# Middle phase of a three-phase layer: tokens transposed by DMA in place of TensorE, and a new order of the statistics, the normalising and the softmax in a step

**Profile.** The page is one execution under the profiler, slowest core; times in us unless marked ns, Lnnn a source line. Parts: engine busy times, 40 slices in busy tenths (PEclk is TensorE's granted clock), DMA queues, the critical chain, the costliest instruction groups (busy, mean ns, idle before and its releaser), DMA issues. The chain is left out here.

```text
span 1949.1 us, 50920 instructions
## 1 busy us (share of the span) xinstructions
PE 1800.0 (92%) x21934; PEld 1092.3 (56%) x21934; DVE 1218.0 (62%) x2547; ACT 770.6 (40%) x1258; POOL 409.5 (21%) x473
## 2 busy tenths in 40 slices
PE   5999999999946899999999958999999999999999
PEld 2666666666633566666666635555555555555554
DVE  5777777777746767666676637555555555555554
ACT  3454555545324545454545414323222222222221
POOL 3566656565431000010101000000000000000000
PEclk9999999999858999999999987999999999999999
DMA  3112121211140112121211024222222222222210
GB/s 106 57 43 76 46 73 46 73 61 42 36 140 17 34 37 64 34 66 34 66 34 50 18 90 125 65 66 68 69 67 69 67 68 77 81 67 65 65 33 33
DMA packets 142058, 118.29 MB, mean 61 GB/s; under 512 B 78883, under 2 KB 141350, under 8 KB 141862
## 3 DMA queue, kind: packets, MB, share of 16 engines
q1 hardware_dynamic: 141862, 115.40, 19.4%
HBM read 65.04 MB, written 37.75 MB: 53 GB/s over the span
## 5 line engine op out<-in xcount | busy, mean ns | idle before, releaser
L898 ACT ACTIVATE mlp_act<-mlp_u_ps,mlp_u_bias,mlp_u_scale 128x512 f32<-128x512 f32 x192 | 149.3, 777 | 500.7 <-PE mlp_u_ps L1075 500.7
L977 DVE TENSOR_SCALAR mlp_act_high<-mlp_act,mlp_act_scale 128x512 f16<-128x512 f32 x192 | 93.2, 486 | 337.4 <-ACT mlp_act L898 297.1
L1092 PE MATMUL mlp_y_ps<-mlp_w_high,mlp_act_high 128*128 128x384 f16 x768 | 250.4, 326 | 1.0 <-DVE mlp_w_low L969 1.0
L1094 PE MATMUL mlp_y_ps<-mlp_w_high,mlp_act_low 128*128 128x384 f16 x768 | 250.4, 326 | 0.0
L1093 PE MATMUL mlp_y_ps<-mlp_w_low,mlp_act_high 128*128 128x384 f16 x768 | 250.4, 326 | 0.0
L1073 PE MATMUL mlp_u_ps<-mlp_zT_high,mlp_w_high 128*128 128x512 f16 x576 | 219.4, 381 | 5.6 <-DVE mlp_w_low L1050 5.6
L1074 PE MATMUL mlp_u_ps<-mlp_zT_low,mlp_w_high 128*128 128x512 f16 x576 | 219.3, 381 | 0.0
L1075 PE MATMUL mlp_u_ps<-mlp_zT_high,mlp_w_low 128*128 128x512 f16 x576 | 219.3, 381 | 0.0
L979 DVE SCALAR_TENSOR_TENSOR mlp_act_low<-mlp_act,mlp_act_scale,mlp_act_high 128x512 f16<-128x512 f32 x192 | 144.2, 751 | 6.9
L851 POOL TENSOR_SCALAR mlp_minus_mean<-mlp_mean_var 128x4 f32<-128x4 f32 x16 | 3.7, 234 | 640.6 <-DVE mlp_mean_var L942 640.6
L278 POOL TENSOR_TENSOR gnn_scores<-gnn_scores,gnn_row_max 128x768 f32<-128x768 f32 x64 | 94.3, 1474 | 167.9 <-DVE gnn_row_max L477 167.9
(11 more groups left out here) (337 smaller groups left out, 4819.2 us busy)
## 6 DMA issues: line engine op xcount, KB each, us to landing
gnn_x_in<-in_x_dram SPq DMA_DIRECT2D x16, 768.0 KB, 4.6
x_dram<-gnn_x_out SPq DMA_DIRECT2D x16, 768.0 KB, 4.7
mix_x_in<-x_dram SPq DMA_DIRECT2D x16, 768.0 KB, 6.1
h_dram<-mix_h_out SPq DMA_DIRECT2D x16, 768.0 KB, 4.3
mlp_h_in<-h_dram SPq DMA_DIRECT2D x16, 768.0 KB, 4.8
mlp_x_in<-x_dram SPq DMA_DIRECT2D x16, 768.0 KB, 6.3
out_dram<-mlp_out SPq DMA_DIRECT2D x16, 768.0 KB, 3.6
mlp_w_staging<-in_L_ffn_W_dram SPq DMA_DIRECT2D x6, 768.0 KB, 8.7
```

The lines of the kernel that those rows point to most:

```text
L898: s_.activation(act32[:, c % 2, :], u_ps[c % BANKS][:], ACT.Gelu, bias=ubias[:, c:c + 1], scale=us[:, 0:1]).then_inc(gelu_done, 1)
L1092: mm(y, ah[:, c % RING, tk], w2h[:, c, :], start=c == 0, stop=False)
L1094: last = mm(y, al[:, c % RING, tk], w2h[:, c, :], start=False, stop=c == FC - 1)
```

**Old kernel.**

| | before |
|---|---|
| median of 3 runs | 1947.14 us |
| profiled execution | 1950.85 us, span 1949.1 us |
| mean granted TensorE clock | 0.967 |
| TensorE busy, whole span | 1800.0 us (92%) |
| VectorE / ScalarE busy | 1218.0 us / 770.6 us |
| 770 to 1104 us (ten steps of the middle phase): TensorE busy | 312.27 us of 334.00 |
| the same: VectorE / ScalarE busy, granted clock, DMA share | 225.31 us / 165.94 us, 1.00, 0.14 |

**Computes.**

```python
h0 = layernorm(x)                       # LN without weights
normed = LN(h0, g1, b1)                 # LN again, with weights
scores = sigmoid(normed @ Wr + br)
idx = top_k(-scores, 10)                # 10 of 64 tokens get attention
q, k, v = normed @ Wq + bq, normed @ Wk + bk, normed @ Wv + bv
attn_out = softmax(q k^T / sqrt(32)) v @ Wo + bo        # 12 heads
pooled = sum over tokens of scores / sum(scores) * normed
mix_out = (normed + scores * pooled) @ Wm + bm
h = h0 + where(picked, attn_out, mix_out)
```

**Modification.** The TensorE transposes `nT_of` and ScalarE's copies `nT_out` are removed. In their place the sync queue issues eight transposing DMAs a step (4 tiles, high and low part, 128x384 each), directly from SBUF to SBUF, for step s+2 in `body(s)`. The statistics are computed for step s+3, near the end of VectorE's list, instead of for s+2 in its middle. The first normalising on ScalarE now follows the exponential of the logits, and all four high parts of the tokens come ahead of the first k eviction; the logits move up on TensorE and VectorE. The transpose of the softmax result (`turn_p`) moves ahead of the turn of the scatter matrix and of projection 4.

```diff
--- before.py
+++ after.py
...
@@ -1306,13 +1307,25 @@
                 sp.dma_start(brow[:, n, :], row(t)).then_inc(brow_in, 16)
             sp.dma_start(xin[:, 1], x1_v[1]).then_inc(x_in[1], 16)
 
+            def turn(s):
+
+                reach(sp, t_done, TILES * (s - 2))
+                for t in range(TILES):
+                    c = slice(P * t, P * t + P)
+                    sp.wait_ge(zl_done, TILES * s + t + 1)
+                    for n, of in enumerate((zh, zl)):
+                        sp.dma_start_transpose(out=nT[:, s % NB, :, n, c], in_=of[:, s % NB, t, :]).then_inc(nT_in, 16)
+
+            turn(0)
             for s in range(-1, STEPS + 1):
+                if 2 <= s + 3 < STEPS:
+                    sp.wait_ge(h0_done, TILES * (s + 2))
+                    sp.dma_start(xin[:, (s + 3) % 2], x1_v[s + 3]).then_inc(x_in[(s + 3) % 2], 16)
+                if s + 2 < STEPS:
+                    turn(s + 2)
                 if s >= 1:
                     sp.wait_ge(h_done, TILES * s)
                     sp.dma_start(h_v[s - 1], hb[:, (s - 1) % 2]).then_inc(h_st[(s - 1) % 2], 16)
-                if 2 <= s + 3 < STEPS:
-                    sp.wait_ge(h0_done, TILES * (s + 2))
-                    sp.dma_start(xin[:, (s + 3) % 2], x1_v[s + 3]).then_inc(x_in[(s + 3) % 2], 16)
             for n in range(2):
                 sp.wait_ge(h_st[n], 16 * (STEPS // 2))
 
@@ -1351,9 +1364,8 @@
                 g.memset(t[:], 0.0).then_inc(zeroed, 1)
             pool.wait_ge(tops_done, NW + 1)
             g.partition_all_reduce(topa[:], tops[:], P, RMAX).then_inc(topall_done, 1)
-            for s in range(-1, STEPS + 1):
-                if s + 2 < STEPS:
-                    ln(s + 2)
+            for s in range(1, STEPS):
+                ln(s)
 
         @block.scalar
         def _(act):
@@ -1374,12 +1386,6 @@
                     reach(act, ns_done, s - 2)
                 s_.activation(zh[:, s % NB, t, :], h0[:, s % 4, t, :], ACT.Copy, scale=r2[:, t:t + 1])\
                     .then_inc(zh_done, 1)
-
-            def nT_out(s, k):
-                act.wait_ge(nT_done, KC * s + k + 1)
-                if k == 0:
-                    reach(act, t_done, TILES * (s - 2))
-                s_.copy(nT[:, s % NB, k], A[:]).then_inc(nTe_done, 1)
 
             def score_exp(s):
                 act.wait_ge(lgb_done, s + 1)
@@ -1438,39 +1444,32 @@
             def body(s):
                 tail, main, proj, norm = flags(s)
                 prev, nx, ah = s - 1, s + 1, s + 2
-                if proj:
-                    nT_out(nx, 0)
                 if main:
                     picked_high(s)
                 if proj:
-                    nT_out(nx, 1)
+                    score_exp(nx)
+                if norm:
+                    for t in range(3):
+                        first_norm(ah, t)
                 if main:
                     q_high(s)
-                if proj:
-                    nT_out(nx, 2)
-                    score_exp(nx)
-                    kv_high(nx, 0)
                 if norm:
-                    for t in range(TILES):
-                        first_norm(ah, t)
-                if proj:
-                    kv_high(nx, 1)
-                if norm:
+                    first_norm(ah, 3)
                     for t in range(TILES):
                         z_high(ah, t)
                 if proj:
+                    kv_high(nx, 0)
+                    kv_high(nx, 1)
+                if main:
+                    exp(s)
+                if proj:
                     kv_high(nx, 2)
-                if main:
-                    exp(s)
-                if proj:
                     kv_high(nx, 3)
                 if main:
+                    pT_high(s)
                     scatter_out(s)
                 if proj:
                     kv_high(nx, 4)
-                if main:
-                    pT_high(s)
-                if proj:
                     kv_high(nx, 5)
                 if main:
                     ctx_high(s)
...
@@ -1645,47 +1644,49 @@
                 prev, nx, ah = s - 1, s + 1, s + 2
                 if main:
                     picked_low(s)
+                if proj:
+                    logits(nx)
                 if tail:
                     finish(prev, 0)
                     finish(prev, 1)
                 if main:
                     q_low(s)
+                if proj:
+                    sigmoid(nx)
                 if tail:
                     finish(prev, 2)
                 if norm:
-                    stats(ah)
+                    z_low(ah, 0)
+                    z_low(ah, 1)
                 if tail:
                     finish(prev, 3)
-                if proj:
-                    logits(nx)
-                    kv_low(nx, 0)
-                    sigmoid(nx)
-                    kv_low(nx, 1)
-                if norm:
-                    z_low(ah, 0)
-                    z_low(ah, 1)
-                if main:
-                    score_max(s)
                 if norm:
                     z_low(ah, 2)
                     z_low(ah, 3)
                 if proj:
+                    kv_low(nx, 0)
+                    kv_low(nx, 1)
+                if main:
+                    score_max(s)
+                if proj:
                     kv_low(nx, 2)
                 if main:
                     score_norm(s)
                 if proj:
                     kv_low(nx, 3)
+                if main:
+                    pT_low(s)
+                if proj:
                     compare(nx)
                     kv_low(nx, 4)
-                if main:
-                    pT_low(s)
-                if proj:
                     lists(nx)
                     kv_low(nx, 5)
                 if main:
                     ctx_low(s)
                 if proj:
                     kv_low(nx, 6)
+                if s + 3 < STEPS:
+                    stats(s + 3)
                 if main:
                     rows_low(s)
 
@@ -1793,6 +1794,7 @@
                     v.scalar_tensor_tensor(out=wl[:, n, k, :], in0=wst[:, n, k, :], scalar=gs[:, n, k:k + 1],
                                            in1=wh[:, n, k, :], op0=ALU.mult, op1=ALU.subtract).then_inc(wl_done, 1)
             dve.wait_ge(vb_done, 1)
+            stats(1)
             for s in range(-1, STEPS + 1):
                 body(s)
 
@@ -1805,16 +1807,6 @@
                 mm(out, sh, mh, start=first, stop=False)
                 mm(out, sl, mh, start=False, stop=False)
                 return mm(out, sh, ml, start=False, stop=last)
-
-            def nT_of(s, k):
-                if k == 0:
-                    pe.wait_ge(zl_done, TILES * (s + 1))
-                    reach(pe, cTe_done, s - 1)
-                reach(pe, nTe_done, KC * s + k)
-                for n, c in enumerate((zh, zl)):
-                    for t in range(TILES):
-                        last = nc.tensor.transpose(A[:, n, P * t:P * t + P], c[:, s % NB, t, P * k:P * k + P], id16[:])
-                last.then_inc(nT_done, 1)
 
             def picked(s):
 
...
@@ -1830,14 +1822,14 @@
                 last.then_inc(ns_done, 1)
 
             def turn_scatter(s):
-                reach(pe, nTe_done, KC * min(s + 2, STEPS))
+                reach(pe, cTe_done, s)
                 for t in range(TILES):
-                    last = nc.tensor.transpose(A[0:ROWS, 0, P * t:P * t + P], ch4(t), id16[:])
+                    last = nc.tensor.transpose(A[0:ROWS, P * t:P * t + P], ch4(t), id16[:])
                 last.then_inc(cT_done, 1)
 
             def log_of(s):
 
-                pe.wait_ge(nTe_done, KC * (s + 1))
+                pe.wait_ge(nT_in, ZT * (s + 1))
                 reach(pe, rank_done, s)
                 for t in range(TILES):
                     c = slice(P * t, P * t + P)
...
@@ -1955,26 +1945,20 @@
             def body(s):
                 tail, main, proj, norm = flags(s)
                 prev, nx = s - 1, s + 1
-                if proj:
-                    nT_of(nx, 0)
                 if main:
                     picked(s)
+                if proj:
+                    log_of(nx)
                 if tail:
                     scatter(prev, 0)
-                if proj:
-                    nT_of(nx, 1)
-                if tail:
                     scatter(prev, 1)
                 if main:
                     queries(s)
-                if proj:
-                    nT_of(nx, 2)
                 if tail:
                     for t in (2, 3):
                         mix(prev, t)
                         scatter(prev, t)
                 if proj:
-                    log_of(nx)
                     kv(nx, 0)
                     kv(nx, 1)
                 if main:
@@ -1984,16 +1968,14 @@
                     kv(nx, 2)
                     kv(nx, 3)
                 if main:
+                    turn_p(s)
                     turn_scatter(s)
                 if proj:
                     kv(nx, 4)
```

(23 more changed lines are left out.)

**After the run.** The edit saved 0.89% of the run time.

| | before | after |
|---|---|---|
| median | 1948.37 us (4 runs) | 1932.14 us (4 runs, 1928.66 to 1933.25) |
| ratio to before | | 0.9911, 95% interval 0.9892 to 0.9931 |
| span of the profiled execution | 1949.1 us | 1931.5 us |

The change makes the kernel 16.2 us faster, 0.9%. First the page of the kernel after: its busy lines (engine, busy us, share of the span) and the granted clock in 40 slices.

A forecast was written before the change was run, and what follows sets the result against it. TensorE was taken to set the middle phase's pace: 15 steps x 1.9 = 28 us off, 4 us back at the first step, 5 us more from the old bank wait, so 1947 - 29 = 1918 us, range 1900 to 1935.

The forecast's parts named there:

- TensorE sets the pace, and its transposes cost 1.35 us a step (three groups of eight at 0.45 us): Middle phase: TensorE's queue idles only for short waits; removing three groups of eight transposes saves 1.35 us a step.
- 1.9 us a step from the transposes and the waits for their copy and for the picked tokens: Middle step on TensorE: 1.35 us of transposes and waits of 0.26 and 0.28 us go, together 1.9 us.
- a quarter of the bank wait: TensorE's wait for the k bank: if really gone, up to 20 us more gain; 5 us of it was counted.
- 15 steps: Middle phase: 15 steps each become 1.9 us shorter, 28 us off in all.
- The transposing DMAs cost nothing: Eight transposing DMAs a step land in 2.4 us, tokens ready about 20 us before first use: no wait expected.
- The new softmax wait cancels the old bank wait, and 5 us remain: TensorE: the scores' transpose, one value projection earlier, may wait as long as the 1.33 us k-bank wait; 5 us gain kept.
- The first step loses 4 us: Start of the middle phase: ScalarE's normalising, 2.50 + 2.12 us, precedes the first k eviction with nothing hiding it; about 4 us.
- The rival: Every middle step: 4.6 us of normalising delays the first k eviction, TensorE stalls fully; 45 us more, 1992 us; slower 0.07.
- nearly 1 us to spare: Middle steps: by the forecast's reading of the order, normalising before the first k eviction leaves this margin against the rival's stall.

**Why the prediction came out nearly right, and where its 14 us went.**

The kernel was forecast at 1918 us (1900 to 1935) and took 1932.14: faster, as forecast, but by 16.2 us and not by 29. The main cause of the gain is that a middle step became shorter, 33.75 to 31.97 us, by moving the token transposes from TensorE to the DMA queue together with an order that keeps TensorE busy in the time so freed: the DMAs alone shortened a step by 0.64 us, the order alone (with the transposes left on TensorE, though without ScalarE's copies) by 0.43 us, both by 1.78 us. The largest part of what is missing, 5 of 14 us, is one wait ahead of the transpose of the softmax result, which grew from 0.30 to 2.05 us a step; nearly as much, 4.6 us, is missing because fewer steps than forecast became shorter.

**TensorE sets the pace, and its transposes cost 1.35 us a step (three groups of eight at 0.45 us): right.** With 24 unread transposes a step put back into the new kernel, a step went from 31.97 to 33.32 us, exactly 1.35 more, and the kernel from 1932.14 to 1947.69 us. (The Trainium skill, "TensorE: Matmul & The Clock Gate", section "Wait — 56ns, not 53.3ns?", gives 55.6 ns from start to start for matmuls of 128 columns at the full clock; the trace agrees, 0.45 us for eight.)

**1.9 us a step from the transposes and the waits for their copy and for the picked tokens: right in sum, by luck, and wrong in its parts.** The step became 1.78 us shorter. But with the DMAs alone and the old orders kept, a step lost only 0.64 us (33.11), and the kernel took 1937.67 us: the picked tokens' wait grew from 0.28 to 0.74 us, since transposes no longer covered it, and the wait for the k bank from 1.33 to 1.63 us. The new order was worth 1.14 us a step on top; with it and the transposes still on TensorE (no copies on ScalarE) a step took 33.32 us, so 0.71 of the 1.78 us comes only from both together. The forecast had put nearly everything down to the transposes and had treated the order as neutral, but for a quarter of the bank wait. It had put at nothing two waits that the new order shortened, that for the low part of the turned softmax result (0.90 to 0.31 us) and that for the bank of the v projections (0.85 to 0.70 us). With them and with the bank wait gone (1.33 us), and the softmax wait 1.75 us longer, the waits and transposes add up to 2.2 us a step; the 0.4 us down to the measured 1.8 is not explained. What was left out nearly cancelled, and that is why the sum came out.

**15 steps: wrong, 13.** The interval into the last step was already 32.00 us before the change, since in it the k bank's wait of 1.33 us was missing, with nothing being normalised, and so was one group of transposes; and the first one still belongs to the start. Neither got shorter (31.96 us now, and 33.38 where it was 33.25). 13 intervals of 1.8 make 23.4 us, where 28 were forecast.

**The transposing DMAs cost nothing: right in the steady steps.** They land in 2.4 us (median) as forecast from the last phase, are issued within 10.6 us and have landed some 13 us before their use. At the start the margin is smaller: once the first pass was put back into its old order, TensorE waited 2.7 us for one of them.

**The new softmax wait cancels the old bank wait, and 5 us remain: this step failed.** The bank wait (1.33 us) did vanish, but the wait ahead of the softmax transpose grew by 1.75 us, from 0.30 to 2.05, so nothing remained. The forecast saw such a wait in the place of the transpose in TensorE's list, one projection earlier. The cause is VectorE's list: there the low part of k projection 2 stands ahead of the softmax sum, and VectorE idles 1.99 us for that projection while the exponential is long ready. (In the kernel before the pair stood in the same order, but the projection was there in time.) With the sum, reciprocal and multiplication moved ahead of that low part, and TensorE's list untouched, the wait fell to 0.19 us, a step to 30.11 us and the kernel to 1899.10 us. So the time that seemed bound to the earlier transpose was lost to one pair of calls.

**The first step loses 4 us: right in size, too simple in cause.** The phase's first picked tokens came 3.6 us later. This is the difference of two things: the DMAs brought them 1.8 us forward (57.39 us from the first normalising with DMAs alone, 59.17 before), and the new order put them 5.4 us back (62.76). TensorE stood 7.7 us for a bank that was evicted only after the normalising, and that was more than the 2.50 + 2.12 us of the forecast: ScalarE first stood 3.01 us for the statistics from GpSimd, a term that the forecast did not have. That the loss still came out near 4 us is luck: the gain from the DMAs, which the forecast did not have here either, made up for it. With the old order in this first pass alone, the picked tokens came 6.3 us earlier and the kernel took 1923.90 us. The clock is not the cause. From 604.5 to 618 us the granted clock was 0.50, the level of 1.2 GHz, and it was full on both sides; but it fell before the bank wait, after TensorE had waited 4.6 us for another operand, and it fell in the same place, 42 us after the first normalising, in the kernel without the bank wait. (The Trainium skill, "TensorE: Matmul & The Clock Gate", section "What's actually happening", has two levels, 1.2 GHz for an engine that was idle and 2.4 GHz for a busy one; the trace agrees, with 0.50 and 1.00.)

**The rival did not happen.** It had the 4.6 us of normalising ahead of the first k eviction stall TensorE in every step, for 1992 us. In the steady steps no wait for the k bank is left at all: the normalising ends before the first k projection does, and ScalarE then waits 0.84 us for that projection. The forecast had nearly 1 us to spare here, and was right. This is ScalarE in the kernel after:

```profile
791.79 2.12 ACT L1387 ACTIVATE mix_z_high<-mix_h,mix_rstd_second 128x384 f16<-128x384 f32 x4
794.74 0.69 ACT L1400 ACTIVATE mix_k_high<-mix_proj_ps,mix_k_bias 128x512 f16<-128x512 f32 x1 [0.84 <-PE mix_proj_ps L1809]
```

The 14 us between forecast and measurement: 4.6 us because fewer steps gained, and each a little less, 5 from the softmax wait, and 2.1 from the phases on both sides, which the change does not touch (the stretch ahead of the phase alone differed by up to 4.9 us from one kernel's trace to another's), less 0.3 at the start. That makes the 11.4 us by which the profiled executions, 17.6 us apart, fall short of the 29. The medians are only 16.2 us apart, which adds 1.4 us, and the kernel before was forecast from 1947.14 us and has 1948.37 us with its fourth run, which adds 1.2.

**What to carry to other kernels.**

Work taken from the bounding engine does not pay in full where it had covered a wait: the same 24 transposes were worth 0.64 us a step when taken out of the old order (with their copies), and cost 1.35 when put back into the new one. When an operation on the bounding engine moves up, follow its inputs through the lists of the other engines; a call that waits for later work, in front of one whose input is ready, is a stall that no busy share shows (here 1.9 us a step on an engine that is busy in 63% of the whole span; without it the 15 intervals of the phase took 28 us less). Count the steps in which a gain can occur one by one at both ends of the pipeline, and look at the first pass by itself, as nothing hides a chain there.

**What the runs showed of the hardware.**

A transposing DMA from SBUF to SBUF of 128x384 float16 lands in 2.4 us (median; 2.3 to 4.7), but holds its issuing queue for about 1.26 us (1.18 to 1.60 in the step shown), where the two plain transfers of 768 KB behind it hold it for 0.51 and 0.58 us. Eight of them take the queue for 10.6 us of a 32 us step, and a store or load behind them waits: the store of the finished rows was issued at 804.04 us, though VectorE had written the last of them by 794.4. (The Trainium skill, "Advanced Engine Details and Errata", section "X-Bar Transpose (TRN2)", says that such transfers are as fast as plain ones; at issue they are not here, and their rate once under way was not measured by any run.) Twice the DMA share, 0.28 in place of 0.14, slowed nothing that a row shows: the load of the phase's input landed in 6.1 us before and after, and its store in 4.3 and 4.5 us.
